# Six changes in the start, the scan, the projections and the attention of a Mamba block and an attention layer

**Profiler page.** One profiled execution on the slowest core, in us unless ns is written; L12 is line 12 of the kernel. 1 busy time (PEld: TensorE's weight loads), 2 busy tenths in 40 slices (PEclk: granted clock), 3 DMA queues, 4 the chain that ended last, 5 costly groups with the idle time before them and its releaser, 6 DMA issues. The chain is left out here.

```text
span 1021.7 us, 10369 instructions; the slowest of 8 cores (1011.3 to 1021.7 us)
## 1 busy us (share of the span) xinstructions
PE 824.6 (81%) x3420; PEld 454.0 (44%) x3420; DVE 762.1 (75%) x926; ACT 469.4 (46%) x754; POOL 603.2 (59%) x418
## 2 busy tenths in 40 slices
PE   1569969988977767978889766898888896998798
PEld 1433423334422222423334325676667784654455
DVE  5269999899999989997999973354665551667754
ACT  4444844555653553465667545142234221343252
POOL 3037768678868877887989874232323380156453
PEclk9858877759855555856999897998999997999699
DMA  6352634254172161330601009521433259045001
GB/s 186 114 124 68 139 82 106 71 127 112 49 155 82 47 190 41 72 85 21 155 21 53 1 10 303 161 62 52 145 113 103 83 174 257 26 105 142 1 1 42
DMA packets 69605, 99.14 MB, mean 97 GB/s; under 512 B 6832, under 2 KB 29616, under 8 KB 69552
## 3 DMA queue, kind: packets, MB, share of 16 engines
q1 hardware_dynamic: 69552, 98.48, 35.9%
HBM read 70.08 MB, written 26.21 MB: 94 GB/s over the span
## 5 line engine op out<-in xcount | busy, mean ns | idle before, releaser
L434 POOL TENSOR_TENSOR s_hc<-s_h,s_C_in 128x512 f32<-128x512 f32 x256 | 333.0, 1321 | 140.0 <-DVE s_h L724 62.2
L588 ACT ACTIVATE s_dt_ps<-s_dt_ps,s_negA 128x512 f32<-128x512 f32 x256 | 167.8, 660 | 179.4 <-PE s_dt_ps L891 178.0
L905 PE MATMUL s_dtx_ps<-s_both_in,s_spread 64*128 64x512 f32 x256 | 147.2, 609 | 83.2 <-DVE s_dtxB L707 63.8
L891 PE MATMUL s_dt_ps<-s_both_in,s_spread 64*128 64x512 f32 x256 | 163.3, 639 | 18.6 <-DVE s_h L724 18.6
L707 DVE TENSOR_TENSOR s_dtxB<-s_dtx_ps,s_B_in 128x512 f32<-128x512 f32 x224 | 149.9, 669 | 34.5 <-PE s_dtx_ps L905 34.0
L724 DVE TENSOR_TENSOR_SCAN s_h<-s_dt_ps,s_carry,s_dtxB 128x512 f32<-128x512 f32 x128 | 160.9, 1269 | 7.2 <-issue 7.2
L724 DVE TENSOR_TENSOR_SCAN s_h<-s_dt_ps,s_dtxB 128x512 f32<-128x512 f32 x128 | 154.6, 1208 | 0.6 <-DVE s_dtxB L707 0.6
L905 PEld LDWEIGHTS s_dtx_ps<-s_both_in,s_spread 64*128 64x128 f32 x256 | 55.8, 235 | 182.6 <-DVE s_dtxB L707 115.4
L1293 POOL TENSOR_TENSOR s_w_tail<-s_raw,s_w_head 128x1536 fp32r<-128x1536 f32 (+1 forms) x20 | 58.5, 2932 | 123.9 <-ACT s_w_head L1182 105.4
L913 PE MATMUL s_y_ps<-s_hc,s_gather 128*32 128x512 f32 x512 | 96.4, 837 | 2.5 <-POOL s_hc L434 2.5
L891 PEld LDWEIGHTS s_dt_ps<-s_both_in,s_spread 64*128 64x128 f32 x256 | 59.2, 232 | 76.1 <-DVE s_h L724 67.6
(11 more groups left out here) (325 smaller groups left out, 1587.4 us busy)
## 6 DMA issues: line engine op xcount, KB each, us to landing
both_s<-s_parts SPq DMA_DIRECT2D x32, 256.0 KB, 3.0
s_both_in<-both_s SPq DMA_DIRECT2D x32, 256.0 KB, 6.2
s_C_in<-C_s SPq DMA_DIRECT2D x32, 256.0 KB, 7.8
s_k_stack<-k_s SPq DMA_DIRECT2D x12, 512.0 KB, 8.7
k_s<-s_kq_out SPq DMA_DIRECT2D x8, 512.0 KB, 3.7
s_raw<-down_w SPq DMA_DIRECT2D x15, 256.0 KB, 4.0
s_raw<-gate_w SPq DMA_DIRECT2D x14, 256.0 KB, 3.1
s_raw<-up_w SPq DMA_DIRECT2D x14, 256.0 KB, 3.5
```

What stands on the lines that cost most here:

```text
L434: nc.gpsimd.tensor_tensor(hc[:, w % 8], h[:, w % 8], C_in[:, it % 2, v % 4], ALU.mult).then_inc(multiplied, 1)
L588: nc.scalar.activation(decay(w), decay(w), ACT.Exp, scale=negA[:, i:i + 1]).then_inc(exp_done, 1)
L891: nc.tensor.matmul(decay(w), spread[0:64, q], both_in[0:64, u, r, :], start=True, stop=True).then_inc(dt_ready, 1)
L905: nc.tensor.matmul(dtx_ps[:, n % 2], spread[64:P, q], both_in[64:P, u, r, :], start=True, stop=True).then_inc(dtx_ready, 1)
```

**Timings so far.**

- time, median of three: 1031.87 us
- the profiled execution: 1023.48 us, span 1021.7 us
- PE / DVE / ACT / POOL busy: 81% / 75% / 46% / 59%
- the scan's GpSimd product (L434): 256 times, 1321 ns
- the scan itself (L724): 256 times, 1269 and 1208 ns
- product by B (L707): 224 times, 669 ns
- DMA: 99.14 MB, mean 97 GB/s

**Reference program.**

```python
# x: (4, 1024, 512); the Mamba block, then attention, each on layernorm(x), each added to x
def _mamba(u, ...):
    zxbcdt = u @ in_proj_w.T
    z, x, Bc, Cc, dt_raw = jnp.split(zxbcdt, splits, axis=-1)      # 512, 128, 128, 512, 128 columns
    dt = jax.nn.softplus(dt_raw @ dt_proj_w.T + dt_proj_b)
    ...
        h = dA * h + (dt_t * x_t)[..., None] * B_t[:, :, None, :]  # dA = exp(dt_t * A), 32 states
        y = jnp.einsum('bgpn,bgn->bgp', h, C_t)
    ...
    y = (y + x * D_param) * jax.nn.silu(z)
    return y @ out_proj_w.T
# then h + silu(xn @ gate_w.T) * (xn @ up_w.T) @ down_w.T
# attention, 16 heads of 32:
    scores = jnp.einsum('bhtd,bhsd->bhts', Qf, Kf) * scale         # causal
    attn = jax.nn.softmax(scores, axis=-1)
    return (attn @ V) @ Wp
```

**Change tried.** In the first stage, the columns of `in_w` are reordered on the host so that those needed first are columns 0 to 511; these are loaded and split first, the rest after. The block that loaded the selector and made the identity is folded into the first stage. The first chunk's parts go straight from `parts` to `both_in`, in sixteen transfers. The subtractions that make the part tails run on GpSimd for seven chunks of eight. Keys and queries have six places instead of four, and the loads of stacks 1 come later. GpSimd adds the probabilities by head, in four operations instead of one, and VectorE picks the own rows, in the last iteration, in eight operations.

```diff
-    ROWS = {"dt_raw": 10, "x": 4, "B": 5} | {f"C{m}": 6 + m for m in range(4)} | {f"z{m}": m for m in range(4)}
+    ROWS = {"dt_raw": 0, "x": 1, "B": 2} | {f"C{m}": 3 + m for m in range(4)} | {f"z{m}": 7 + m for m in range(4)}
+    FIRST = 4 * P
...
+        def in_columns(c, cols):
+            return w_raw[c][:, cols], w_head[:, c, cols], w_tail[:, c, cols], norm1[:, c:c + 1]
+
+        weights = [in_columns(c, slice(0, FIRST)) for c in range(NC)]
         weights.append((dtw_raw, dtw_head[:, :], dtw_tail[:, :], 1.0))
+        rest = [in_columns(c, slice(FIRST, FF)) for c in range(NC)]
+        ALL_W = len(weights) + len(rest)
+        to_load = lambda it: 16 * (4 + DMAS * (it // 2)) if it % 2 == 0 else 16 * DMAS * (it // 2 + 1)
...
+        def part_tails(ops, eng, t, m):
+
+            eng.wait_ge(soft, SOFT_STEPS * (NC * t + m) + 12)
+            ops.tensor_tensor(parts[:, 1, :].bitcast(F32R), log_w, parts[:, 0, :], ALU.subtract)
+            eng.wait_ge(soft, SOFT_STEPS * (NC * t + m) + 13)
+            ops.tensor_tensor(parts[:, 3, :].bitcast(F32R), inv_w, parts[:, 2, :], ALU.subtract).then_inc(soft, 1)
...
                 sp.dma_start(norm1[:, :], d["norm1"]).then_inc(const_loaded, 16)
+                for c in range(NC):
+                    sp.dma_start(w_raw[c][:, 0:FIRST], d["in_w"][P * c:P * (c + 1), 0:FIRST]).then_inc(w_loaded[c], 16)
                 sp.dma_start(dt_bias[:, :], d["dt_b"]).then_inc(const_loaded, 16)
                 sp.dma_start(negA[:, :], d["A_log"]).then_inc(const_loaded, 16)
                 sp.dma_start(D_all[:, :], d["D"]).then_inc(const_loaded, 16)
                 sp.dma_start(norm2[:, :], d["norm2_blocks"]).then_inc(const_loaded, 16)
+                sp.dma_start(dtw_raw, d["dt_w"]).then_inc(w_loaded[NC], 16)
                 for c in range(NC):
-                    sp.dma_start(w_raw[c], d["in_w"][P * c:P * (c + 1), :]).then_inc(w_loaded[c], 16)
-                sp.dma_start(dtw_raw, d["dt_w"]).then_inc(w_loaded[NC], 16)
+                    sp.dma_start(w_raw[c][:, FIRST:FF], d["in_w"][P * c:P * (c + 1), FIRST:FF]).then_inc(rest_loaded, 16)
+                sp.dma_start(persist["own"][:, :], d["own"]).then_inc(persist["own_loaded"], 16)
 
                 sp.wait_ge(turned, NS)
                 sp.dma_start(xb[:, :, :], x_v[1]).then_inc(x_loaded, 16)
 
+                first = slice(0, STATE)
                 store_x(0)
                 repeat_x(0, 0)
+                for n in range(4):
+                    sp.dma_start(x_in[STATE * n:STATE * (n + 1), 0], x_ch[first, :]).then_inc(cx_loaded[0], 16)
+                sp.wait_ge(o_free[bank(0, "B")], freed(0, "B"))
+                for n in range(4):
+                    sp.dma_start(B_in[STATE * n:STATE * (n + 1), 0], staged[first, STAGED.index("B"), :]).then_inc(loaded[0], 16)
+                store(0, "C0")
+                store(0, "B")
+                sp.wait_ge(A_ready, 1)
+                staged_all(0, "C0")
+                for n in range(4):
+                    sp.dma_start(C_in[STATE * n:STATE * (n + 1), 0],
+                                 d["C_s"][0, :, 0:TT].rearrange("(r n) t -> n r t", n=STATE)).then_inc(cx_loaded[0], 16)
+                sp.wait_ge(soft, SOFT_STEPS)
+                for r in range(REP):
+                    for n in range(4):
+                        sp.dma_start(both_in[STATE * n:STATE * (n + 1), 0, r].bitcast(F32),
+                                     parts[STATE * r:STATE * (r + 1), n, :]).then_inc(first_parts[r], 16)
                 repeat_x(0, 1)
-                store(0, "B")
-                store(0, "C0")
-                store_parts(0, 0)
-                load(0)
...
+                nc.gpsimd.memset(ident[:, :], 0.0).then_inc(persist["ident_ready"], 1)
+                pool.wait_ge(persist["ident_ready"], 1)
+                nc.gpsimd.affine_select(out=ident[:, :], in_=ident[:, :], compare_op=ALU.not_equal, fill=1.0, base=0,
+                                        pattern=[[-1, P]], channel_multiplier=1).then_inc(persist["ident_ready"], 1)
...
+                            if after == SOFT_TAILS:
+                                part_tails(nc.gpsimd, pool, half, m)
...
-                    nc.scalar.activation(parts[:, 0, :].bitcast(F32R), log_w, ACT.Copy)
+                    act.wait_ge(soft, SOFT_STEPS * n + 10)
+                    if n > 1:
+                        act.wait_ge(parts_stored, 64 * (n - 1))
+                    elif n:
+                        for r in range(REP):
+                            act.wait_ge(first_parts[r], 64)
+                    nc.scalar.activation(parts[:, 0, :].bitcast(F32R), log_w, ACT.Copy).then_inc(soft, 1)
+                    act.wait_ge(soft, SOFT_STEPS * n + 12)
                     nc.scalar.activation(parts[:, 2, :].bitcast(F32R), inv_w, ACT.Copy).then_inc(soft, 1)
...
+                act.wait_ge(rest_loaded, 64)
+                for raw, head, _, scale in rest:
+                    nc.scalar.activation(head, raw, ACT.Copy, scale=scale).then_inc(w_head_done, 1)
...
-                            if after == SOFT_TAILS:
-                                part_tails(half, m)
...
+                    if t == 0 and c == 0 and name == "C1":
+                        pe.wait_ge(w_ready, ALL_W)
...
+                    if w < REP:
+                        pe.wait_ge(first_parts[w], 64)
...
-                pe.wait_ge(w_ready, NC + 1)
                 for name in OUTS[:EARLY]:
                     for c in range(chunks(name)):
+                        if name == "dt_raw":
+                            pe.wait_ge(w_ready, c + 1)
+                        if name == "dt0":
+                            pe.wait_ge(w_ready, len(weights))
                         product(0, name, c)
...
-    NQK = 12
+    NQK, SLOTS_KQ = 12, 6
...
                 for n in range(NQK):
                     store_out(n)
-                    if n in (5, 6):
-                        load_k(n - 5)
-                    if n in (9, 10):
-                        load_q(n - 9)
+                    if n == 5:
+                        load_k(0)
+                    if n == 9:
+                        load_q(0)
+                    if n == 10:
+                        load_k(1)
+                load_q(1)
                 maxima(0)
...
-                def pick_rows():
-
-                    pool.wait_ge(x_loaded, 32)
-                    for e, rows in enumerate((x_own, x_odd)):
-                        nc.gpsimd.tensor_scalar(rows[:, :, :], rows[:, :, :], own[:, e:e + 1], None, ALU.mult).then_inc(x_ready, 1)
-                    pool.wait_ge(x_ready, 2)
-                    nc.gpsimd.tensor_tensor(x_own[:, :, :], x_own[:, :, :], x_odd[:, :, :], ALU.add).then_inc(x_ready, 1)
-
                 for it in range(ITS):
                     for n, k in enumerate(ADDS):
                         blk, = STEPS[k]
-                        pool.wait_ge(exp_done, 4 * (NSTEP * it + k + 1))
-                        if n == 0:
-
-                            pool.wait_ge(av_done, NSTEP * it + 1)
-                        else:
-                            pool.wait_ge(added, len(ADDS) * it + n)
-                        acc = row_sum[:, it % 2, :, first_query(blk):OWN]
-                        nc.gpsimd.tensor_tensor(acc, acc, prob[:, k % 2, :, 0:width(blk)], ALU.add).then_inc(added, 1)
-                    if it == 1:
-                        pick_rows()
+                        for hh in range(4):
+                            pool.wait_ge(exp_done, 4 * (NSTEP * it + k) + hh + 1)
+                            if n == 0:
+
+                                pool.wait_ge(av_done, NSTEP * it + 1)
+                            else:
+                                pool.wait_ge(added, 4 * (len(ADDS) * it + n - 1) + hh + 1)
+                            acc = row_sum[:, it % 2, hh, first_query(blk):OWN]
+                            nc.gpsimd.tensor_tensor(acc, acc, prob[:, k % 2, hh, 0:width(blk)], ALU.add).then_inc(added, 1)
...
-                            act.wait_ge(kq_stored[n % 4], 16 * (n // 4))
-                        nc.scalar.activation(kq_out[:, 0, n % 4, :].bitcast(F32R), o_ps[:, n % 4, :], ACT.Copy).then_inc(copied, 1)
+                        if n >= SLOTS_KQ:
+                            act.wait_ge(kq_stored[n % SLOTS_KQ], 16 * (n // SLOTS_KQ))
+                        nc.scalar.activation(kq_out[:, 0, n % SLOTS_KQ, :].bitcast(F32R), o_ps[:, n % 4, :], ACT.Copy).then_inc(copied, 1)
...
+                def pick_rows(i):
+
+                    if i == 0:
+                        dve.wait_ge(x_loaded, 32)
+                    nc.vector.tensor_scalar(x_own[:, i, :], x_own[:, i, :], own[:, 0:1], None, ALU.mult).then_inc(x_ready, 1)
+                    dve.wait_ge(x_ready, 2 * i + 1)
+                    nc.vector.scalar_tensor_tensor(x_own[:, i, :], x_odd[:, i, :], own[:, 1:2], x_own[:, i, :],
+                                                   ALU.mult, ALU.add).then_inc(x_ready, 1)
...
```

(50 more changed lines are left out.)

81 lines of the change are left out of this document (37 added, 44 removed).

**Effect.** New time over old: 0.9639, so faster.

The changed kernel takes 993.83 us, the median of four runs (993.03 to 997.48), against 1031.63 for the kernel before (four runs, 1027.59 to 1032.28). The ratio is 0.9639, 95% interval 0.9607 to 0.967. In some executions the cores of one die show a lower granted clock and take longer (997.48 us here, 1002.38 and 1009.89 of the kernel with four places, 1005.97 of the one with chained sums, further down): the medians have them, the ratios do not. The profiled execution has a span of 991.8 us on its slowest core, against 1021.7.

The account below looks back on a forecast made before the run. VectorE was taken to bound the scan's first half (218 of 230 us busy). Start 15, scan 10, projections 6 and attention 10.5 and 4 sum to 45.5 us off 1031.87, about 987; predicted 988 us, range 968 to 1010.

Parts of the forecast that it names:

- the term: Scan's first half: without the part tails VectorE has some 14 us less, GpSimd some 18 more; 10 us taken.
- Start: Up to the first scan: earlier first transfer, fewer columns split first, parts straight into SBUF; together 15 us.
- The first two terms: Start: first transfer without the selector block's wait, some 2 us; splitting only columns 0 to 511 first, 4 us.
- The third: Start: parts straight into SBUF instead of through DRAM; the scan follows in about 6 instead of 15 us: 9 us.
- Projections: Key stores queue behind the loads of the stacks; six places give back at most 8 us, 6 taken.
- 10.5 us for the picks: Attention: picking rows holds VectorE from 940.72 to 956; moved to VectorE in the last iteration, it gives back 10.5 us.
- 4 us for the sums: Attention: sums by head shorten the other stalls, 2.9 and 3.4 us, by perhaps 2 us each: 4 us.
- The strongest way to the other side: GpSimd limits the scan, first half 15 us longer, other gains lost; about 1038 us; slower by over 0.5%: 0.02.

Follow-up runs that it names:

- the one with chained sums: The changed kernel with each of GpSimd's sums by head waiting for the one before it; 988.29 us, ratio 0.9574.

**Why the prediction was right in its sum, and where it was wrong.**

The prediction gave 988 us, 968 to 1010; it took 993.8. (Its own sum, 45.5 us off 1031.87, gives 986.4.) The 45.5 us were near the 37.8 measured, and that is in part luck: two terms were too large, one too small, one had the wrong sign, and they offset each other.

**The main cause is that VectorE no longer makes the part tails**, the two subtractions for each chunk of channels, which GpSimd now makes for seven chunks of eight. With that part of the change alone the kernel took 1019.3 instead of 1030.9 us, and the scan's first half got 15.2 us shorter, of 15.9 that the whole change shows there: nearly half of the 33.9 us that the median core gained. The prediction said that VectorE bounds this half and that GpSimd has room; both hold: GpSimd's share rose from 169 to 192 of 230 us, and the scan follows VectorE. The size was off. It took both subtractions of a chunk for as long as the second (7.31 us for six), so 14 us less for VectorE, and counted 10 of them, as GpSimd would be nearly full. The first of the two took 2166 ns against 1141, 15.2 us for seven; together 23.2 us of subtractions left VectorE on the slowest core, 21.1 on the median one. Three of the fourteen took 3.87 to 4.03 us, where the same subtraction takes 0.69 with GpSimd idle. Of the 21.1, 3.2 came back as longer times of VectorE's other operations and 2.3 as idle time. So the term was mis-sized: 10 forecast, 15.9 measured. The Trainium skill, page "SBUF — State Buffer", section "Who interferes with whom", says that an instruction of VectorE with two inputs in SBUF contends with one of GpSimd that reads SBUF, and that one with at most one such input, outside the two-port modes, does not. By that rule, the trace agrees: the tails have both inputs in SBUF, while the scans, which read one input from PSUM, kept 1208 and 1210 ns with GpSimd at 169 and at 192 of 230 us.

**Start: 15 us forecast, 6.9 measured.** The first two terms, an earlier first transfer and fewer columns to split ahead of the projection, held: its first product came 5.95 us earlier, of 6 forecast. The third, 9 us for the first chunk's parts going straight into SBUF, failed. It took the issue of four transfers and a landing for the whole way. In the changed kernel the last tail was made at 39.5 us, the parts went out at 42.3, and their transfers landed 2.8 to 7.4 us after their issue, median 5.1, as 1 MB of loads of C had been issued 1.8 us ahead of them; the wait before VectorE's first product stayed at 12.8 us, of 13.8. With the loads of C put behind them they landed in 1.9 to 2.0 us, and the first scan came 8.0 us earlier: that is the missing term. But C came later then, GpSimd started at 61 us, and some 6 of those 8 us were gone by the end of the scan's first half.

**Projections: 6 us forecast, 4.7 measured, for another reason.** The prediction took the gain for that of six places for keys and queries instead of four. With four places in the changed kernel the stretch is no longer (69.6 against 71.3 us). What is left is that the keys of the second group of heads are loaded later: the store of the first group's queries then lands in 12.5 instead of 17.6 us, with four places as with six, and the first score comes 7 us earlier. It waits for the first stacks whether the copies waited or not. No run put the order of the loads back alone. Behind that wait, 3.75 us of TensorE without work, its granted clock is 0.50 for 6 us.

**Attention: 10.5 us for the picks was right, 4 us for the sums had the wrong sign.** With the picking of the own rows of x put back on GpSimd the attention took 10.2 us more. The eight picks on VectorE cost nothing in the last iteration. The step that failed is that shorter sums of probabilities shorten VectorE's stalls: they went from 2.9 to 3.1 us in the second iteration, and in the first from 0.8 and 3.35 to one of 5.28. With one sum for four heads put back the attention took 1.4 us less, and at a like clock the first iteration is 1.4 us shorter with one sum than by head. Sums by head don't wait for each other, so GpSimd leaves no pause, and VectorE's operation waits for the end of the series and not of one sum. With each sum made to wait for the one before it, the same operations left a pause every 1.14 us, no stall was over 1.0 us, and the attention took 7.3 us less.

The strongest way to the other side did not come: GpSimd did not become the limit of the scan. TensorE's granted clock was not the same in both: 0.819 to 0.830 over the cores before and 0.822 to 0.844 after, in the scan's first half 0.739 and 0.759 (0.754 with the tails alone moved), in the second iteration of the attention 0.87 and 0.91 (medians). What share of the differences comes by it stays open, in the touched stretches too.

**What to carry to other kernels.**

When VectorE and GpSimd share a stage, sum each VectorE group's mean against the same operation's time with GpSimd idle: what is above it is stall, and moving that operation to GpSimd can give back more than its own work (here 15.9 us for fourteen subtractions of 0.69), though less than the 21.1 that they had taken. Where it can't be moved, look at how GpSimd's operations follow each other: here a series without pauses held VectorE like one long operation, and a wait for the one before cost 0.15 us a sum and let it in. A transfer put ahead of the chain's own is paid by the chain; but what is put behind may be what another engine starts on, so follow both before counting the gain.

**What the runs showed that I had not expected.**

- Splitting an operation of GpSimd in four made VectorE's stall longer (0.8 and 3.35 us became one of 5.28), as independent operations overlap by 0.03 us instead of pausing for 0.15.
- The smallest operations were hit as hard as large ones: a multiplication of 128x16 elements took 0.17 or 5.39 us. The Trainium skill, page "SBUF — State Buffer", section "Who interferes with whom", counts tensor_scalar, which this one is, among the operations that can enter a two-port mode, in which VectorE contends with GpSimd; the stall fits that.
- After 3.75 us without work TensorE's granted clock was 0.50 for 6 us, and its matmuls of 512 columns took 0.63 instead of 0.39 us.
- Transfers of 64 KB from SBUF to SBUF took 1.9 to 2.0 us from issue to landing with no load issued just ahead of them, and 2.8 to 7.4 behind 1 MB of loads.
